# Layer L's key normalisation: its row writes moved from VectorE to GpSimd

## The diff under test

GpSimd writes `normed_K` for both batches, in the same steps (12 and 15) and with the same operation, a tensor_scalar of 128x128 for each of two key tiles. VectorE no longer does. GpSimd waits for its own reciprocal root. The branches that the diff adds to VectorE's and ScalarE's `dense` belong to stages that no table gives to those engines, so they emit nothing.

```diff
     "vector": {
-        ... 12: [("stats", "K", 0), ("norm", "K", 1)], 13: [("fin", "A", 0)], 15: [("norm", "K", 0)], 17: ...
+        ... 12: [("stats", "K", 0)], 13: [("fin", "A", 0)], 17: ...
     "gpsimd": {
-        9: [("stats", "K", 1)], 13: [("stats", "K", 0)], 16: [("resA", "A", 0), ("oproj", "A", 0)],
+        9: [("stats", "K", 1)], 12: [("norm", "K", 1)], 13: [("stats", "K", 0)], 15: [("norm", "K", 0)],
+        16: [("resA", "A", 0), ("oproj", "A", 0)],
...
                 elif stage in ("stats", "ff2"):
                     inverse_root(name)
-                elif stage == "norm" and k in "AF":
+                elif stage == "norm" and k == "K":
+                    pool.wait_ge(rstd_ready[name], 1)
+                    for t in range(KT):
+                        last = pool.tensor_scalar(normed[name][:, t, :], c_tok[b][:, t, :], mean_var[name][:, t, 0:1],
+                                                  rstd[name][:, t:t + 1], ALU.subtract, ALU.mult)
+                    last.then_inc(normed_ready[name], 1)
+                elif stage == "norm":
```

More of the change, by code:

```diff
@@ L777, in dense @@
                     statistics(norm)
+                elif stage in ("qT", "nT"):
+                    source, read = stage_full(dve, use)
+                    dve.tensor_scalar(normedT[name][:], source[:, 0:P], column("g" + k), column("b" + k), ALU.mult, ALU.add)\
+                        .then_inc(read, 1)
+                elif stage == "ffT":
+                    source, read = stage_full(dve, use)
+                    dve.tensor_copy(normedT[f"C{b}"][:], source[:, 0:P]).then_inc(read, 1)
                 elif stage == "ff1_1":
@@ L866, in dense @@
                         act.activation(to, keys, ACT.Identity, bias=column(k + "k")).then_inc(hi_ready[name], 1)
+                elif stage.startswith("first"):
+                    g = int(stage[-1])
+                    source, read = stage_full(act, use)
+                    act.wait_ge(query_bias, 1)
+                    if g >= 2:
+                        act.wait_ge(first_stacks, g - 1)
+                    plain = first_plain[:, g % 2, :]
+                    act.activation(plain[:, QUERIES], source[:, QUERIES], ACT.Identity, bias=column("first_q", g),
+                                   scale=SCALE[k])
+                    act.activation(plain[:, KEYS], source[:, KEYS], ACT.Identity, bias=column("first_k", g))\
+                        .then_inc(read, 1)
                 elif stage.startswith("parts"):
```

## What the kernel has to compute

```python
# first layer: x -> A -> C -> F (each with a residual and a layer norm), 16 heads of 8, 256 keys
xq  = layer_norm(x, qn_w, qn_b)            # Q: needs F
ctx = layer_norm(context, cn_w, cn_b)      # K: (context - mu) * rsqrt(var + eps) * w + b
q = (xq @ q_w).reshape(B, N, H, D)
k, v = split(ctx @ kv_w)                   # (B, M, H, D) each
attn = softmax(where(xa_mask, neg, einsum('bnhd,bmhd->bhnm', q, k) * scale))
x = x + einsum('bhnm,bmhd->bnhd', attn, v).reshape(B, N, C) @ proj_w + proj_b
h = layer_norm(x, n2_w, n2_b)
return x + gelu(h @ fc1_w + fc1_b) @ fc2_w + fc2_b
```

## Where the time went without the edit

| | |
|---|---|
| time, median of 2 runs | 103.33 us (102.69 to 103.96) |
| profiled execution, its own time | 102.39 us |
| its span, slowest core (all cores) | 100.6 us (99.4 to 100.6) |
| granted TensorE clock, every core | 1.000 |
| busy: PE / DVE / ACT / POOL | 86.7 / 68.1 / 58.9 / 53.5 us |
| chain that ended last: PE / DVE / ACT / POOL / issue | 65% / 12% / 9% / 6% / 6% |

### One profiled run, no edit

How to read it: one execution, slowest core, us unless ns; L and a number is a source line. 1 busy time by engine, 2 the same in 40 slices (tenths; PEclk the granted TensorE clock), 3 DMA queues, 4 the chain that set the end, 5 groups by cost and what they waited for, 6 DMA issues and landing times.

```text
span 100.6 us, 2732 instructions; the slowest of 8 cores (99.4 to 100.6 us)
## 1 busy us (share of the span) xinstructions
PE 86.7 (86%) x935; PEld 65.1 (65%) x935; DVE 68.1 (68%) x313; ACT 58.9 (59%) x132; POOL 53.5 (53%) x120
## 2 busy tenths in 40 slices
PE   5999959979899999999999997759998589977590
PEld 2377649668687675868878785438776468655470
DVE  2238589698979886999879688779641889402501
ACT  5228363499777461996455865175476159759060
POOL 2003044796986885967565996634620689800300
DMA  2999999989979998002600000004400000000000
GB/s 68 199 287 241 280 323 305 271 198 275 346 138 200 321 383 322 24 0 39 173 7 0 0 7 0 0 0 97 118 0 0 3 0 7 0 0 0 7 26 26
DMA packets 6749, 11.79 MB, mean 117 GB/s; under 512 B 1232, under 2 KB 4944, under 8 KB 6736
## 3 DMA queue, kind: packets, MB, share of 16 engines
q1 hardware_dynamic: 6736, 11.62, 41.0%
HBM read 8.08 MB, written 0.13 MB: 82 GB/s over the span
## 4 chain that ended last, share of the span: by engine, by line
PE 65%; DVE 12%; ACT 9%; POOL 6%; issue 6%; POOLq 1%; DVEq 0%
PE turn_bank L484 14%; PE head_bank L507 10%; DVE shifted L662 5%; POOL shifted L947 5%; PE score_bank L465 4%; PE stage_bank L542 4%; PE score_bank L451 4%; PE turn_bank L536 3%; ACT probsT L828 3%; PE turn_bank L633 2%; PE head_bank L605 2%; PE score_bank L610 2%; PE head_bank L529 2%; PE turn_bank L557 2%; PE head_bank L557 2%
## 5 line engine op out<-in xcount | busy, mean ns | idle before, releaser
L828 ACT ACTIVATE probsT<-turn_bank 128x512 f32<-128x512 f32 x48 | 27.6, 597 | 11.3 <-PE turn_bank L484 11.0
L484 PE MATMUL turn_bank<-pack_values,shifted 128*128 128x128 f32 x192 | 27.7, 277 | 1.9 <-POOL shifted L947 1.5
L484 PEld LDWEIGHTS turn_bank<-pack_values,shifted 128*128 128x128 f32 x192 | 21.2, 141 | 4.9 <-POOL shifted L947 2.9
L947 POOL TENSOR_SCALAR shifted<-shifted,neg_max_A 128x256 f32<-128x256 f32 x28 | 13.8, 508 | 7.6 <-DVE neg_max_A L662 7.5
L947 POOL TENSOR_SCALAR shifted<-shifted,neg_max_C 128x256 f32<-128x256 f32 x31 | 14.7, 491 | 4.4 <-DVE neg_max_C L662 4.4
L947 POOL TENSOR_SCALAR shifted<-shifted,neg_max_L 128x256 f32<-128x256 f32 x28 | 13.1, 486 | 7.3 <-DVE neg_max_L L662 7.3
L662 DVE CUSTOM_DVE_ANT_0 shifted<-score_bank,mask_L 128x256 f32<-128x256 f32 x32 | 11.7, 419 | 2.2 <-PE score_bank L465 2.2
L662 DVE CUSTOM_DVE_ANT_0 shifted<-score_bank,bias_a 128x256 f32<-128x256 f32 x32 | 11.7, 418 | 1.5 <-PE score_bank L465 1.5
L662 DVE CUSTOM_DVE_ANT_0 shifted<-score_bank,bias_c 128x256 f32<-128x256 f32 x32 | 11.5, 419 | 1.2 <-PE score_bank L465 1.2
L845 ACT ACTIVATE headsT<-head_bank 128x256 f32<-128x256 f32 x12 | 4.6, 386 | 5.5 <-PE head_bank L507 5.4
L873 ACT ACTIVATE pack_late<-pack_late,pack_start 128x128 fp32r<-128x128 f32 (+1 forms) x8 | 3.2, 447 | 5.9 <-DVE pack_late L735 5.9
(11 more groups left out here) (218 smaller groups left out, 167.2 us busy)
## 6 DMA issues: line engine op xcount, KB each, us to landing
bias_a<-in_bias_self SPq DMA_DIRECT2D x4, 512.0 KB, 9.0
bias_c<-in_bias_cross SPq DMA_DIRECT2D x4, 512.0 KB, 8.6
stacks_C<-qk_parts_C SPq DMA_DIRECT2D x8, 192.0 KB, 7.8
stacks_A<-qk_parts_A SPq DMA_DIRECT2D x8, 128.0 KB, 2.7
pack_last<-in_pack_last SPq DMA_DIRECT2D x1, 832.0 KB, 10.5
stacks_A<-qk_parts_A SPq DMA_DIRECT2D x4, 192.0 KB, 6.2
pack_late<-in_pack_late SPq DMA_DIRECT2D x1, 768.0 KB, 7.6
vectors<-in_vectors SPq DMA_DIRECT2D x1, 704.0 KB, 10.4
```

The lines of the kernel that those rows point to most:

```text
L484: last = pe.transpose(out[:, at:at + P], shifted[:, u % N_SHIFTED, n, kt * P:(kt + 1) * P], identity)
L828: act.activation(probsT[:, half % N_PROBS, j, :, :, :].rearrange("p n t q -> p (n t q)"), turn_bank[u % T_BANKS][:], ACT.Exp).then_inc(exp ...
L947: pool.tensor_scalar(at, at, -1.0, neg_max[jobs[i]][:, h:h + 1], ALU.mult, ALU.add)\
```

## Forecast, written ahead of the run

The prediction took TensorE to set the pace where the change acts. Its terms, 0 on one side and at most 0.2 us on the other, summed to no change: 103.2 us, range 102.4 to 104.1 us.

## On the chip

The kernel now needs 0.88% more time.

The changed kernel takes 104.13 us (median of 27 runs; 103.02 us before, 26 runs); with the executions left out that the chip ran in its slower state, its time is 1.0088 times that of before, 95% interval 1.0059 to 1.0117. That is slower by 0.9%, within the 2% that was forecast as likeliest, but the difference is clear of the noise, and the time lies just above the range.

What follows compares the result with a forecast made beforehand.

Steps and rivals of the forecast that it cites:

- the price of GpSimd's instruction: A pair of 128x128 tiles on GpSimd, scaled from its 128x256 shift of 0.485 us, was estimated at 0.5 to 0.7 us.
- the idle time in front of the residual: On GpSimd, 0.43 us idle before the residual absorbs most of a 0.6 us push; residual some 0.17 us late.
- VectorE's relief is worth nothing: The 0.59 and 0.69 us taken from VectorE end in waits for TensorE's scores and the residual: gain 0.
- the transposes of the keys' rows don't wait for GpSimd: Keys' rows are ready near 32.2 and 37.0 us, before TensorE's transposes at 33.59 and 40.42 us.
- what follows the sum of job A takes the delay up: VectorE's short wait for scores after this sum absorbs its delay of some 0.17 us; at most 0.2 us is lost.
- The strongest way to a slower time: A GpSimd pair takes 1.2 us or slows VectorE; residual and sum 0.8 us or more late, TensorE held up: about 104.4 us.

## Review

### Why the prediction was wrong

The main cause of the outcome: GpSimd writes the keys' rows in 2 x 1.58 us, both in its queue ahead of the residual of job A, where the forecast had put 1.0 to 1.4 us in all. On core 3, one of the least held-up, the residual starts at 38.03 instead of 36.61 us, VectorE's sum of job A waits 2.89 us for it instead of 0.53, and TensorE then waits 0.34 + 0.91 us that it had not waited before. With the second pair put behind the residual, and nothing else altered, those waits of TensorE were gone and the time was 0.9992 (0.9933 to 1.0051) of the kernel before, against 1.0088 (1.0059 to 1.0117) for the change. The step that failed is the price of GpSimd's instruction; a second one, the idle time in front of the residual, made it worse.

- **Right: VectorE's relief is worth nothing.** The prediction said that the 0.59 and 0.69 us taken from VectorE end in waits for TensorE's scores and for the residual. They did: VectorE's busy time fell from 68.1 to 66.6 us, and the wait ahead of its sum of job A grew. With the second pair behind the residual, VectorE had the same relief, its sum of job A was hardly late, and the kernel was still not faster (0.9992).
- **Right: the transposes of the keys' rows don't wait for GpSimd.** The rows of batch 1 are ready at 32.11 us on core 3, the transpose comes at 32.56; those of batch 0 at 37.14 against 39.44.
- **Wrong: the price of the instruction, 0.5 to 0.7 us a pair.** This term was scaled from GpSimd's shift, 128x256 in 0.485 us. A pair measured 1.58 us, 2.3 to 3.2 times as much. The shift does a mult and an add; the normalisation a subtract and a mult. Scaling by shape alone was sound: with the shift's own arithmetic, a pair took 0.72 us. With one scalar a constant, a 128x128 took 0.37 us with mult and add (0.72 for the pair) and 0.73 us with subtract and mult (1.42 for the pair); with both scalars from columns and no subtract, 0.448 us against 0.795. Shape, operands and stretch were the same in the last two, so the arithmetic makes that difference. The Trainium skill, "GPSIMD Engine Reference", section 4.1 (Engine selection), calls GpSimd's one-input operations roughly line-rate; the forms without subtract, 0.37 to 0.45 us beside 0.34 us on VectorE, agree with that roughly; the subtract form at 0.795 us does not, and the measurement decides. The Trainium skill, "Perfetto Trace Analysis", section "GPSIMD Engine Instruction", says to time GpSimd's instructions by the spacing of their starts and not by the reported span. Here the two agree: the row of 1.58 us at 30.53 is followed by the next start at 32.10.
- **Wrong: 0.43 us of idle time ahead of the residual.** The forecast let that gap of the slowest core take up most of the second pair. It was a late transfer, which that core had and core 3 did not: there the residual followed the shifts without a gap (33.74 + 2.90, then 36.61). So nothing in front of the residual could take up even a shorter pair. In the kernel whose second pair took 0.72 us (the first 1.42), the residual started 10.50 us after the last scores of job C0, which lie ahead of everything that was moved, against 9.81 us before (37.13 - 26.63 and 36.61 - 26.80, core 3 of either kernel). That is 0.7 us late and not 0.17.
- **Partly right: what follows the sum of job A takes the delay up.** It takes up about 0.4 us and no more. Counted from those scores on core 3, a residual 0.7 us late lengthened the span by 0.3 us and had TensorE wait 0.42 us; in the changed kernel it was 1.75 us late and lengthened the span by 1.33 us, with 1.25 us of TensorE waiting. The forecast's 0.2 us would have been taken up; the real delay was not.
- **The risk was named, with the wrong size behind it.** The strongest way to a slower time was a pair of 1.2 us, a late residual and sum, and late maxima that hold up TensorE, for 104.4 us. That is in the main what happened. TensorE waited for the sum of job A and the closing of job C, and VectorE was not slowed by its neighbour, which was named as the other way. The pair was longer still and the time 104.13 us, just over the upper end of 104.1. It should not have stood at the edge, but in the middle: the only evidence against it was a row of another operation.

The two pairs don't weigh alike. With the first alone on GpSimd the least held-up core took 99.05 us (99.1 before), with the second alone 100.0 us, with both 100.5 us. The first alone disappears in 0.96 + 0.30 us of idle time upstream. With both, the first uses those gaps up and the second comes on top, 3.16 - 1.26 = 1.90 us, of which 1.75 us reached the residual.

The span of the least held-up core grew by 1.4 us, that of the median core by 1.1 us, the time by 0.9 us. The time is set by the slowest of eight cores, and that core is often held up ahead of this stretch by other things; why the two delays do not simply add was not traced.

### What to carry to other kernels

Cost a moved instruction by its own operation, engine and shape: a row of another arithmetic on the same engine was off by more than a factor of two. Then add it to the receiving engine's queue up to the next result that another engine waits for, and look for slack there on several cores, since a gap that one core owes to a late transfer is not slack. If the work is not urgent, put it behind that result: the same 1.58 us cost about 0.9 us of span ahead of the residual, and behind it, in the wait for job A's variance, close to nothing (99.2 us against 99.1 for the least held-up core).

### What the hardware showed that was not expected

- On GpSimd, a tensor_scalar of 128x128 in f32 takes 0.73 us with subtract then mult and one column scalar, 0.795 us with two; with mult then add 0.37 us and 0.448 us; with add then mult and two column scalars 0.448 us. Subtract was seen only as the first operation. A second scalar read from a column adds 0.07 to 0.08 us.
- VectorE writes the same rows with the same subtract and mult in 0.34 us each (median of the kernel before). Why subtract is slow on GpSimd these runs don't tell.
